# A two-layer mixture-of-experts tower: experts in pairs, a combine stage with a later step, a projection with another order of work

**Profile.** The page is one execution under the profiler, slowest core; times in us unless marked ns, Lnnn a source line. Parts: engine busy times, 40 slices in busy tenths (PEclk is TensorE's granted clock), DMA queues, the critical chain, the costliest instruction groups (busy, mean ns, idle before and its releaser), DMA issues. The chain is left out here.

```text
span 2151.7 us, 49246 instructions
## 1 busy us (share of the span) xinstructions
PE 1768.7 (82%) x14415; PEld 1521.4 (71%) x14415; DVE 1135.8 (53%) x3675; ACT 876.8 (41%) x1800; POOL 812.0 (38%) x872
## 2 busy tenths in 40 slices
PE   5888249999999999999995868887554189999990
PEld 3655249999999999999993535656444167777770
DVE  3787726665565665666665846665656312222224
ACT  2655125444445444445443645554111033333330
POOL 7888731111111111111112323332577634544541
PEclk9989669999999999999997988999555589999995
DMA  5333221121212121212214532221010055544547
GB/s 133 103 107 106 65 78 50 51 56 49 58 48 59 50 58 49 60 48 54 53 33 153 217 146 80 85 85 32 32 40 16 10 162 156 138 129 129 147 132 240
DMA packets 224846, 188.23 MB, mean 87 GB/s; under 512 B 28256, under 2 KB 194189, under 8 KB 222706
## 3 DMA queue, kind: packets, MB, share of 16 engines
q1 hardware_dynamic: 194784, 145.06, 23.7%
q0 software_dynamic: 21248, 32.04, 4.8%
q10 hardware_dynamic: 8594, 8.40, 1.2%
HBM read 110.51 MB, written 85.24 MB: 91 GB/s over the span
## 5 line engine op out<-in xcount | busy, mean ns | idle before, releaser
L1048 POOL DMA_INDIRECT YT<-e_y_t,e_place x152 | 148.5, 977 | 696.8 <-DVE e_y_t L1175 680.1
L1065 PE MATMUL ps<-e_xT,e_w1s 128*128 128x128 f32 x2432 | 322.2, 276 | 0.4 <-ACT e_xT L1124 0.4
L1071 PE MATMUL ps<-e_xT,e_w3s 128*128 128x128 f32 x2432 | 321.7, 275 | 0.0
L1087 PE MATMUL ps<-w,e_g_t 128*128 x2432 | 321.3, 275 | 0.0
L1117 ACT ACTIVATE e_gate_t<-ps 128x512 f32<-128x512 f32 x304 | 181.5, 597 | 284.6 <-PE ps L1065 284.6
L1065 PEld LDWEIGHTS ps<-e_xT,e_w1s 128*128 128x128 f32 x2432 | 296.8, 192 | 0.6 <-ACT e_xT L1124 0.6
L1071 PEld LDWEIGHTS ps<-e_xT,e_w3s 128*128 128x128 f32 x2432 | 296.6, 192 | 0.0
L1087 PEld LDWEIGHTS ps<-w,e_g_t 128*128 128x128 f32 x2432 | 295.7, 192 | 0.2 <-issue 0.2
L1161 DVE TENSOR_TENSOR e_g_t<-e_gate_t,ps 128x512 f32<-128x512 f32 x304 | 209.2, 688 | 104.2 <-PE ps L1071 101.6
L2133 POOL DMA_INDIRECT YT<-i_y_t,i_place x192 | 182.9, 953 | 208.2 <-DVE i_y_t L2181 166.6
L2155 ACT ACTIVATE i_h_t<-ps,i_b_t 128x320 f32<-128x320 f32 x256 | 132.2, 527 | 239.1 <-PE ps L2195 238.2
(11 more groups left out here) (270 smaller groups left out, 2612.6 us busy)
## 6 DMA issues: line engine op xcount, KB each, us to landing
i_w<-in_L_ffn_W SPq DMA_DIRECT2D x128, 256.0 KB
f_bd<-BD SPq DMA_DIRECT2D x128, 128.0 KB, 2.6
BD<-d_pos SPq DMA_DIRECT2D x15, 1024.0 KB, 3.8
XS<-filler SPq DMA_DIRECT2D x38, 325.0 KB, 4.2
w<-in_L_ffn_W SPq DMA_DIRECT2D x48, 256.0 KB, 3.4
e_x<-XS SPq DMA_DIRECT2D x152, 70.0 KB
YT<-filler SPq DMA_DIRECT2D x38, 256.0 KB, 4.0
i_x<-XS SPq DMA_DIRECT2D x64, 130.0 KB
```

Of the source, the lines that this page charges most:

```text
L1048: nc.gpsimd.indirect_dma_start(out=YT0, out_offset=bass.IndirectOffsetOnAxis(ap=place[:, n % RING:n % RING + 1], axis=0), in_=y[:, n % RIN ...
L1065: last = nc.tensor.matmul(p1[p][:, bass.ts(c, P)], w1s[:, p, bass.ts(c, P)], xT[:, m % 2, :], start=True, stop=True)
L1071: last = nc.tensor.matmul(p3[p][:, bass.ts(c, P)], w3s[:, p, bass.ts(c, P)], xT[:, m % 2, :], start=True, stop=True)
L1087: last = nc.tensor.matmul(py[p][:, 0:D], g[:, p, c, :], w2[:, bass.ds(e, 1), c, :].rearrange("p o d -> p (o d)"), start=(c == 0), stop=(c ...
```

**Timings so far.**

| what | value |
|---|---|
| median of 3 runs (lowest to highest) | 2165.69 us (2161.7 to 2169.46) |
| the profiled execution: its own time, its span | 2153.52 us, 2151.7 us |
| layer 0 combine, by the table of windows | about 1145 to 1260 us |
| of it 1180 to 1200 us: PE, DVE, ACT, POOL busy; DMA share | 16.36, 16.11, 13.28, 7.97 us; 0.62 |
| layer 1 projection | about 1490 to 1716 us |
| of it 1560 to 1580 us: PE, DVE, ACT, POOL busy; granted clock | 11.02, 11.14, 2.79, 14.78 us; 0.59 |
| the projection's 128 scatters (L1887) | 126.2 us busy, 66.0 us idle before them, 38.1 us of it issue |
| layer 1 experts | about 1720 to 2100 us |
| of it 1900 to 2000 us: PE, DVE, ACT, POOL busy; granted clock | 100.00, 21.48, 35.02, 49.13 us; 1.00 |
| first up matmul of one expert to that of the next, by the timeline | 1895.46 to 1901.23 us |

**Computes.**

```python
# after layer 0's experts (each pick's rows were scattered to YT0)
h = h + _L0_ffn_ref(_layernorm(h), ...)
# layer 1 attention: wn, its projections and the positional scores BD
wn = _layer_norm(w, ln_gamma, ln_beta)        # w is itself _layernorm(h)
BD = _rel_shift(jnp.einsum('ibnd,jnd->ijbn', q_h + r_r_bias, r_k))
attn_out = jnp.einsum('ibe,de->ibd', attn_vec, Wo)
h = h + (w + attn_out)
# layer 1 experts, on x = _layernorm(h)
buckets = jnp.mod(jnp.floor(scores * 8.0).astype(jnp.int32), 64)
flat_e = buckets[:, :2].reshape(-1)
pos = jnp.sum((jnp.cumsum(oh, axis=0) - 1) * oh, axis=1)     # oh: one-hot of flat_e
valid = pos < 320
buf = zeros((64, 320, D)).at[flat_e, pos_c].add(where(valid, x_rep, 0))
h = jax.nn.gelu(jnp.einsum('ecd,edf->ecf', buf, W1) + b1, approximate=False)
y = jnp.einsum('ecf,efd->ecd', h, W2) + b2
out = where(valid, y[flat_e, pos_c], 0).reshape(T, 2, D).mean(axis=1)
```

**Change tried.** In layer 0 combine the sum has three buffers instead of two, and VectorE normalises quad n - 1 and copies the first score row of quad n - 3 in the step in which it takes the statistics of quad n (before: quads n and n - 2). In layer 1 projection VectorE places quad n before it counts and carries quad n + 1 (before: after). Layer 1 experts takes the experts in pairs: the two rests of 64 rows lie in one tile, one on partitions 0 to 63 and one on 64 to 127, so that a pair has five tiles for the transposes, the table of places and the scatters. The down matmuls of the two rests write the two halves of the output partitions in turn. Loads are for a pair, four pairs deep, and the loop is unrolled in full.

```diff
 layer0_combine, VectorE
-        acc = sb("d_acc", [P, 2, QUAD, D])
+        acc = sb("d_acc", [P, 3, QUAD, D])
...
-            for n in range(0, COUNT + 2):
+            for n in range(0, COUNT + 3):
                 if n < COUNT:
                     statistics(n)
-                if n == 2:
+                if n == 3:
                     dve.sem_inc(s["d_pos0"], 1)
-                if 0 < n - 2 < COUNT:
-                    first_row(n - 2)
-                if n < COUNT:
-                    normalised(n)
+                if 0 < n - 3 < COUNT:
+                    first_row(n - 3)
+                if 0 <= n - 1 < COUNT:
+                    normalised(n - 1)
 layer1_project, VectorE
             for n in range(-4, QUADS):
+                if 0 <= n:
+                    placed(n)
                 if 0 <= n + 1 < QUADS:
                     counted(n + 1)
                     carried(n + 1)
-                if 0 <= n:
-                    placed(n)
 layer1_experts (new text; the old one stands above)
+    PAIRS = E1 // 2
+    MAIN = 2 * P
+    LAST = CAP1 - MAIN
+        w1 = sb("i_w1", [P, RING, 2, HID])
+        w2 = sb("i_w2", [P, RING, 2, CH, D])
+        x = sb("i_x", [P, RING, 5, ROW])
+        h = sb("i_h_t", [P, 4, CH, CAP1])
+        y = sb("i_y_t", [P, RING, 5, D])
...
+            for q in range(PAIRS):                      # SyncE
+                r = q % RING
+                reuse(sp, s["i_y"], 2 * q + 1, 2 * RING)
+                reuse(sp, s["i_place"], q, RING)
+                rows = XS1[2 * q * CAP1:(2 * q + 2) * CAP1, :].rearrange("(e c) r -> e c r", e=2)
+                for e in range(2):
+                    sp.dma_start(x[:, r, 2 * e:2 * e + 2, :],
+                                 rows[e, 0:MAIN, :].rearrange("(c t) r -> t c r", t=P)).then_inc(landed[r], 16)
+                    sp.dma_start(x[e * LAST:(e + 1) * LAST, r, 4, :], rows[e, MAIN:, :]).then_inc(landed[r], 16)
...
+            def scatter(q, tiles):                      # GpSimd
+                r = q % RING
+                for t in tiles:
+                    nc.gpsimd.indirect_dma_start(
+                        out=YT1, out_offset=bass.IndirectOffsetOnAxis(ap=place[:, r, t:t + 1], axis=0),
+                        in_=y[:, r, t, :], in_offset=None, bounds_check=TOKENS * PICKS1 - 1,
+                        oob_is_err=False).then_inc(out[r], 16)
...
+            transposed(0)                               # VectorE
+            for q in range(PAIRS + 1):
+                if q > 0:
+                    odd(q - 1)
+                if q + 1 < PAIRS:
+                    transposed(q + 1)
+                if q < PAIRS:
+                    even(q)
...
+            def turned(q):                              # TensorE
+                r = q % RING
+                pe.wait_ge(landed[r], 16 * n_dma * (q // RING + 1))
+                reuse(pe, s["i_xT0"], q, 1)
+                for t in range(4):
+                    nc.tensor.transpose(pT[:, bass.ts(t, P)], x[:, r, t, 0:D], ident[:])
+                reuse(pe, s["i_xT"], q, 1)
+                nc.tensor.transpose(pU[:, 0:P], x[:, r, 4, 0:D], ident[:]).then_inc(s["i_pT"], 1)
...
+            def down(n):
+                q, e = n // 2, n % 2
+                r, k = q % RING, n % 4
+                pe.wait_ge(s["i_h"], CH * done(n))
+                reuse(pe, s["i_y"], n, 2)
+                for t in range(2):
                     for c in range(CH):
+                        last = nc.tensor.matmul(pY[e][:, bass.ts(t, D)], h[:, k, c, bass.ts(t, P)], w2[:, r, e, c, :],
+                                                start=(c == 0), stop=(c == CH - 1))
+                if e == 1:
+                    for c in range(CH):
+                        for half in range(2):
+                            last = nc.tensor.matmul(pY[1][half * LAST:(half + 1) * LAST, MAIN:MAIN + D],
+                                                    h[:, k - 1 + half, c, MAIN:], w2[:, r, half, c, :],
                                                     start=(c == 0), stop=(c == CH - 1))
+                last.then_inc(s["i_pY"], 1)
+
+            turned(0)
+            for q in range(PAIRS + 1):
+                if q < PAIRS:
+                    up(2 * q)
+                if q > 0:
+                    down(2 * q - 1)
+                if q < PAIRS:
+                    up(2 * q + 1)
+                if q + 1 < PAIRS:
+                    turned(q + 1)
+                if q < PAIRS:
+                    down(2 * q)
```

More of the change, by code:

```diff
@@ L1298, in statistics @@
             def statistics(n):
-                p = n % 2
-                reuse(dve, s["d_h"], n, 2)
+                p, a = n % 2, n % 3
+                reuse(dve, s["d_h"], n, 3)
                 dve.wait_ge(got_in[n % RING], 16 * (n // RING + 1))
-                nc.vector.tensor_tensor(acc[:, p], got[:, n % RING, :, 0, :], got[:, n % RING, :, 1, :],
+                nc.vector.tensor_tensor(acc[:, a], got[:, n % RING, :, 0, :], got[:, n % RING, :, 1, :],
                                         ALU.add).then_inc(s["d_acck"], 1)
                 dve.wait_ge(s["d_acck"], done(n))
-                nc.vector.tensor_tensor(acc[:, p], acc[:, p], H[:, n * QUAD:(n + 1) * QUAD, :],
+                nc.vector.tensor_tensor(acc[:, a], acc[:, a], H[:, n * QUAD:(n + 1) * QUAD, :],
                                         ALU.add).then_inc(s["d_acc"], 1)
@@ L1309, in statistics @@
                 for j in range(QUAD):
-                    last = nc.vector.bn_stats(st[:, p, j, :], acc[:, p, j, :])
+                    last = nc.vector.bn_stats(st[:, p, j, :], acc[:, a, j, :])
                 last.then_inc(s["d_st"], 1)
@@ L1331, in normalised @@
                 for j in range(QUAD):
-                    last = nc.vector.tensor_scalar(wn[:, p, j, :], acc[:, p, j, :], mv[:, p, j, 0:1],
+                    last = nc.vector.tensor_scalar(wn[:, p, j, :], acc[:, n % 3, j, :], mv[:, p, j, 0:1],
                                                    rstd[:, p, 1, j:j + 1], ALU.subtract, ALU.mult)
@@ L1419, in summed @@
                 for j in range(QUAD):
-                    last = nc.scalar.activation(H[:, n * QUAD + j, :], acc[:, n % 2, j, :], ACT.Identity,
+                    last = nc.scalar.activation(H[:, n * QUAD + j, :], acc[:, n % 3, j, :], ACT.Identity,
                                                 bias=shift[:, n % 2, j:j + 1], scale=gain[:, n % 2, j:j + 1])
@@ L2085, in layer1_experts @@
     RING = 4
-    PARTS = [(0, P), (P, P), (2 * P, CAP1 - 2 * P)]
-    LAST = CAP1 - 2 * P
+    PAIRS = E1 // 2
+    MAIN = 2 * P
+    LAST = CAP1 - MAIN
     with ctx:
@@ L2090, in sb, with done, reuse @@
             return ctx.enter_context(nc.sbuf_tensor(name, shape, dt))
-        w1 = sb("i_w1", [P, RING, HID])
-        w2 = sb("i_w2", [P, RING, CH, D])
+        w1 = sb("i_w1", [P, RING, 2, HID])
+        w2 = sb("i_w2", [P, RING, 2, CH, D])
         b1 = sb("i_b1_t", [P, E1, CH])
[L2094 to L2099, removed]
-        warm = sb("i_warm", [P, 1])
[L2101 to L2105, removed]
-        blk = ctx.enter_context(nc.Block())
+        b2 = sb("i_b2", [P, RING, 3, D])
+        x = sb("i_x", [P, RING, 5, ROW])
+        place = sb("i_place", [P, RING, 5], I32)
+        xT = sb("i_xT_t", [P, 2, 2, CAP1])
+        h = sb("i_h_t", [P, 4, CH, CAP1])
+        y = sb("i_y_t", [P, RING, 5, D])
+        warm = sb("i_warm", [P, 1])
+        s = sems("i_pT i_xT0 i_xT i_p1 i_h i_pY i_y i_place",
+                 dma="i_b1 i_w0 i_w1 i_w2 i_w3 i_out0 i_out1 i_out2 i_out3")
+        landed, out = [s[f"i_w{r}"] for r in range(RING)], [s[f"i_out{r}"] for r in range(RING)]
+        pT, pU, p1, pY = ps[0], ps[1], ps[2:6], [ps[6], ps[7]]
+        n_dma = 10
+        blk = ctx.enter_context(nc.Block())
+        def done(n):
+            return n + 1
+        def reuse(eng, sem, n, bufs):
+            if n >= bufs:
+                eng.wait_ge(sem, done(n - bufs))
         @blk.sync
@@ L2110, in _ @@
             sp.dma_start(b1[:], A["L1_ffn_b1"]).then_inc(s["i_b1"], 16)
[L2112 to L2119, removed]
@@ L2120, in _ @@
-            pipeline(sp, E1, 0, 0, RING, body)
+            for q in range(PAIRS):
[7 more added lines that the diff above has]
+                    sp.dma_start(x[e * LAST:(e + 1) * LAST, r, 4, :], rows[e, MAIN:, :]).then_inc(landed[r], 16)
+                sp.dma_start(w1[:, r], A["L1_ffn_W1"][2 * q:2 * q + 2].rearrange("e d h -> d e h")).then_inc(landed[r], 16)
+                sp.dma_start(w2[:, r].rearrange("p e c d -> p (e c) d"),
+                             A["L1_ffn_W2"][2 * q:2 * q + 2].rearrange("e (c p) d -> p (e c) d", p=P)
+                             ).then_inc(landed[r], 16)
+                for e in range(2):
+                    sp.dma_start(b2[:, r, e, :], A["L1_ffn_b2"][2 * q + e].partition_broadcast(P)).then_inc(landed[r], 16)
+                sp.dma_start(b2[0:LAST, r, 2, :], A["L1_ffn_b2"][2 * q].partition_broadcast(LAST)).then_inc(landed[r], 16)
```

(68 more changed lines are left out.)

**Effect.** Run time went down by 4.8%.

The kernel takes 2054.52 us (2049.74 to 2063.78, 4 runs) against 2163.69 us for the kernel before (4 runs): a ratio of 0.9518, 95% interval 0.9489 to 0.9546 (the ratio is taken over the runs; the quotient of the two medians is 0.9495). The profiled spans are 2151.7 us before and 2052.1 us after, 99.6 us apart.

The account below looks back on a forecast made before the run. Three stages, each bound by something else (GpSimd's scatters in projection, VectorE's wait for GpSimd in combine, a full TensorE in experts), were to gain 20 + 12 + 20 = 52 us off 2165.69, giving 2114 us, range 2080 to 2142.

Parts of the forecast that it names:

- a transpose less in each pair: Layer 1 experts: a pair drops one transpose, 0.27 us of TensorE's time, 9 us in all.
- some overlap between the two column halves: Layer 1 experts: consecutive rest passes in two column halves may overlap, 30 ns off each, 0.5 us a pair, 15 us.
- the forecast's own best case: Whole kernel: full overlap of the experts' rest passes and no collision in layer 0 combine, about 2080 us.
- collision: Layer 0 combine: VectorE's gain may now run into GpSimd's power (1.64 us), so 12 of 18.6 us were taken.
- The rival of a slower time: Experts: switching halves drains the array, each rest pass costs 279 ns, 73 us more, about 2202 us; slower given 0.07.
- The start of the experts: Layer 1 experts: the first pair loads about 0.74 MB more before anything runs, 4 us back.
- The projection: Layer 1 projection: placing first fills VectorE's 4.65 us idle time, GpSimd becomes the bound; 20 of about 28 us.
- The combine: Layer 0 combine: normalising one step later removes VectorE's 1.16 us wait per step for GpSimd's power; 12 of 18.6 us.

**Why the prediction was wrong: the expert loop gained two and a half times what it was given.**

The forecast was 52 us off, from three stages that add; about 104 us came (by the ratio, 0.9518 of 2163.69 us; the medians are 109 us apart). With the new experts alone the kernel took 2101.51 us, 59.6 us less than before, so the experts are the larger part of the gain, and the rest comes from the combine and the projection.

**Experts: two terms failed, an overlap that was too small and a cost that was put at nothing.** An expert's 320 rows make two tiles of 128 and a rest of 64; in the change the rests of two experts lie in one tile, and their down matmuls write the two halves of the output columns in turn. Forecast was 24 us off the loop: 9 for a transpose less in each pair and 15 for some overlap between the two column halves, at 30 ns off each of 512 passes. No term stood for changes between passes of 64 and of 128 rows or columns. That is why even the forecast's own best case, 2080 us with full overlap and no collision in the combine, was too slow. The traces show 61.8 us, from the first transpose to the last scatter 378.2 us before and 316.4 after. TensorE bounds the loop in both (busy for 100.00 of 100 us between 1840 and 1940 us at a granted clock of 1.00), so what TensorE no longer does is what is gained. There are two causes of about equal size:

- *Two column halves run at once, in full.* Within one half a pass starts every 109 ns; with the halves in alternation, two start together every 109 ns. Half of 512 passes at 109 ns is 28 us. With both rests put into one half, and little else changed, the loop took 29.1 us longer and the kernel 2078.95 us instead of 2054.52. The forecast was right that a pass of 64 columns is no cheaper than one of 128 (109 against 112 ns from start to start), but it took 30 ns off a price of 136 ns, which holds the entries and exits too, where one pass out of two goes. The Trainium skill, TensorEngine Tiling (Array Packing), section Key Properties, says that different tiles can load weights and multiply in parallel; the traces agree, with 6 to 7 ns between the starts of such a pair.
- *Fewer changes between 64 and 128 rows or columns.* The forecast had no such term; it priced a short transpose by its busy time. Each change into a pass of 64 or out of one delays the next weight load here. In the starts of weight loads of the kernel before, 0.31 us lie ahead of the short transpose, 0.20 us behind it, and 0.31 us each ahead of and behind the rests, where 0.11 us is the usual distance: 0.69 us an expert too much. The second load of the rests gives 0.05 back, as it comes 55 ns after the first, so 0.64 us are lost an expert and 1.28 a pair. The pair of the change has full transposes only and one block of rests: 0.31 us ahead and 0.31 behind, so 0.35 us too much. The difference, 0.93 us, is 30 us over 32 pairs. A run that put one short transpose back into each pair lengthened the loop by 12.7 us and one pair by 0.36 us: the same excess of 0.20 and 0.09 us plus one pass of 0.11 us, less 0.05 that the next loads catch up. No run put the second block of rests back; for the rests the cost is read from these distances. The Trainium skill, TensorEngine Tiling (Array Packing), section Key Properties, also says that changing the tiling mode drains TensorE; the traces agree as far as these gaps show it.

One transpose less a pair is 0.11 us, 3.5 us in all, not the 9 us of the forecast, which took its busy time of 0.27 us although transposes start 0.11 us apart. 28, 30 and 3.5 make 61.5 us, against 61.8 measured. Two checks bear this out. With both rests in one half, where no overlap is left, the loop was still 32.7 us shorter than before (345.5 against 378.2 us), and 30 and 3.5 make 33.5. And a pair takes 1.90 us less than two experts did (9.65 against 11.54 us), of which the overlap is 0.87, the changes 0.93 and the transpose 0.11. So nothing is left in the steady part for the unrolled loop or the deeper loads.

**The rival of a slower time did not come.** It said that going from one half to the other drains the array and that every rest pass then costs its whole 279 ns. The passes still last 279 ns each, but the next pass in the other half starts 6 ns after the first. A change of half is not a change of shape; in these traces only the latter costs.

**The start of the experts was right.** 4 us back for the first pair's larger load were forecast; from the last scatter to the first transpose it is 13.0 us before and 16.9 after, 3.9 more. That the larger load is the reason was not tested by a run of its own.

**The projection: right in mechanism, a little small.** VectorE now places the tokens of a quad, a group of four tiles, in their slots before it counts the next quad. Forecast was that placing first fills VectorE's wait for the hash matmuls and that GpSimd then becomes the bound, for 20 us of the 28 that GpSimd waited for slots. From the first rows to the last scatter it took 216.2 us before and 191.4 after, 24.8 less. GpSimd's waits for slots ahead of its scatters fell from 27.9 to 2.3 us, and VectorE's wait in a step shown from 4.65 to 1.71 us. Two parts make up the gain. From the first scatter to the last it is 194.8 us before and 177.0 after, 17.8 less. And the first scatter came 21.4 us after the first rows before and 14.4 after, 7.0 less, as its slots no longer wait for the next quad to be counted. The forecast read its 28 us as one wait in every step; 9.35 of them stood ahead of the first scatter alone.

**The combine: right that the wait goes, wrong about where the collision falls.** VectorE now normalises one step later, so that its gain need not wait for GpSimd's power. Forecast was 12 of 18.6 us, as the small gain might run into the power. The stretch lost 17.3 us: 23.8 in the 15 steps, less 6.5 that the later step adds at the end of the stage, for which the forecast had no term. The gain takes 0.16 us in the midst of the power; it is beside GpSimd's 128x512 copy that VectorE is slow, formerly in the gain (1.02 us), now in the add of H (1.46 us instead of 0.69). In all 13 steps in which the add ran beside the copy it took 1.44 to 1.48 us, in the 3 others 0.69; no run moved the copy, so that the copy is the cause is read from this alone. VectorE is now nearly full there, 19.52 of 20 us between 1180 and 1200 us, against 16.11 before.

So the sum missed by about 52 us, of which some 38 us lie in the expert loop (13 in the overlap and 30 in the changes of shape, less 5.5 that the transpose was priced too high), 5 in the combine and 5 in the projection; the rest is the distance between the profiled spans (99.6 us) and the ratio of all runs.

**What to carry to other kernels.**

Where TensorE is full, read the distances between starts, not the busy times: here a matmul pass of 64 columns cost as much as one of 128 (109 against 112 ns) unless a pass in the other 64 columns ran beside it, and then two went for the price of one. Count the changes between shapes of 64 and 128 as well, since each cost about 0.1 to 0.2 us here, and one block of short work in a pair was cheaper than two short blocks in every expert. When two engines wait for each other in one loop, first move work that depends on neither into the wait, and look for the new bound in the engine that had been waiting.

**What was not expected of the hardware.**

With the rests' passes ordered as all of one half and then all of the other, 15.9 us were lost instead of the full 28: the weight loads of the second half began about 0.49 us after the first of the first half, though that half's eight need 0.71 us to start at 109 ns each. So work in a free half seems to start ahead of work that stands before it in the queue for a busy one; which record belongs to which half is read from the spacing, as the trace does not name it. And VectorE's instructions ran at about their usual length beside GpSimd's power of 128x8 elements (1.64 us; one add of H that lay wholly inside it took 0.69 us), but its gain and its add of H took about 0.8 us longer beside the copy of 128x512.
